# Preparation of a fused convolution and feed-forward kernel: fillers, transposes of W and the second half of the first convolution rearranged

**Profile.** One profiled execution on the slowest core, in us unless ns is written; L12 is line 12 of the kernel. 1 busy time (PEld: TensorE's weight loads), 2 busy tenths in 40 slices (PEclk: granted clock), 3 DMA queues, 4 the chain that ended last, 5 costly groups with the idle time before them and its releaser, 6 DMA issues.

```text
span 138.8 us, 2989 instructions
## 1 busy us (share of the span) xinstructions
PE 134.3 (97%) x1259; PEld 98.5 (71%) x1259; DVE 67.1 (48%) x97; ACT 29.1 (21%) x55; POOL 81.6 (59%) x63
## 2 busy tenths in 40 slices
PE   5999999999999999999999999999999999999992
PEld 4895555888567488886584688874855888888891
DVE  3389384647873281199351732693814423113231
ACT  2512900883000006033000027200000094000000
POOL 2000930199999999949997019978980089900000
PEclk9999999999999999999999999999999999999999
DMA  4999937889996558999226758621078388033043
GB/s 52 333 313 317 368 115 177 207 198 329 286 380 191 148 194 199 344 306 397 113 66 156 241 136 232 239 112 46 0 200 252 86 207 319 6 145 151 5 194 109
DMA packets 17334, 27.30 MB, mean 197 GB/s; under 512 B 1672, under 2 KB 6440, under 8 KB 17320
## 3 DMA queue, kind: packets, MB, share of 16 engines
q1 hardware_dynamic: 15024, 22.82, 54.6%
q10 hardware_dynamic: 2296, 4.28, 9.8%
HBM read 10.31 MB, written 8.39 MB: 135 GB/s over the span
## 4 chain that ended last, share of the span: by engine, by line
PE 97%; issue 1%; POOL 0%; DVE 0%; POOLq 0%
PE ps_y L453 64%; PE ps_conv L441 18%; PE ps_conv L466 3%; PE ps_conv L512 3%; PE ps_conv L517 3%; PE ps_y L441 2%; PE ps_y L491 1%; PE ps_y L479 1%; PE ps_y L487 0%; PE ps_conv L496 0%; DVE xp L426 0%; PE ps_y L473 0%; POOL ident L231 0%; PE ps_conv L484 0%; POOL ident L229 0%
## 5 line engine op out<-in xcount | busy, mean ns | idle before, releaser
L250 POOL TENSOR_TENSOR ct_lo<-ct,ct_hi 128x512 fp32r<-128x512 f32 x32 | 40.4, 1296 | 26.1 <-ACT ct_hi L285 26.1
L376 DVE TENSOR_TENSOR xp<-ps_y,xp 128x512 f32<-128x512 f32 x31 | 21.2, 684 | 40.8 <-PE ps_y L453 38.8
L245 POOL TENSOR_TENSOR xp<-xp,ffn_bias_rows 128x1024 f32<-128x1024 f32 x16 | 37.9, 2396 | 1.3 <-DVE xt L355 1.3
L453 PE MATMUL ps_y<-wt_hi,ct_hi 128*128 128x512 f32 (+1 forms) x132 | 35.3, 389 | 0.3 <-issue 0.3
L453 PE MATMUL ps_y<-wt_lo,ct_hi 128*128 128x512 f32 (+1 forms) x132 | 34.5, 383 | 0.0
L453 PE MATMUL ps_y<-wt_hi,ct_lo 128*128 128x512 f32 (+1 forms) x132 | 34.4, 383 | 0.0
L285 ACT CAST ct_hi<-ct 128x512 fp32r<-128x512 f32 x32 | 19.4, 622 | 69.8 <-DMA ct<-conv 69.0
L453 PEld LDWEIGHTS ps_y<-wt_hi,ct_hi 128*128 128x128 f32 x132 | 23.9, 188 | 10.0 <-issue 5.5
L453 PEld LDWEIGHTS ps_y<-wt_lo,ct_hi 128*128 128x128 f32 x132 | 24.4, 188 | 4.9
L453 PEld LDWEIGHTS ps_y<-wt_hi,ct_lo 128*128 128x128 f32 x132 | 24.4, 188 | 4.9
L441 PE MATMUL ps_conv<-xt,toep 32*32 32x512 f32 x672 | 25.6, 641 | 0.0
(11 more groups left out here) (46 smaller groups left out, 34.7 us busy)
## 6 DMA issues: line engine op xcount, KB each, us to landing
ct<-conv SPq DMA_DIRECT2D x64, 128.0 KB, 2.5
out_dram<-xp SPq DMA_DIRECT2D x15, 512.0 KB, 3.3
xp<-in_x_dram ACTq DMA_DIRECT2D x2, 2048.0 KB, 12.4
xp<-in_x_dram SPq DMA_DIRECT2D x2, 1040.0 KB, 8.8
xp<-in_x_dram SPq DMA_DIRECT2D x2, 1008.0 KB, 7.3
w_nat<-in_L_ffn_W_dram SPq DMA_DIRECT2D x4, 256.0 KB, 7.4
b_nat<-in_L_ffn_lora_B_dram SPq DMA_DIRECT2D x4, 64.0 KB, 6.7
a_nat<-in_L_ffn_lora_A_dram SPq DMA_DIRECT2D x1, 256.0 KB, 6.9
```

The lines of the kernel that those rows point to most:

```text
L245: nc.gpsimd.tensor_tensor(part, part, ffn_bias_rows[:].unsqueeze(1).to_broadcast([P, 2, M]), ALU.add).then_inc(xres_ready, 1)
L250: nc.gpsimd.tensor_tensor(ct_lo[:, o, :], ct[:, o, :], ct_hi[:, o, :].bitcast(F32), ALU.subtract).then_inc(lo_ready, 1)
L376: nc.vector.tensor_tensor(row, ps_y[:, n % QUADS, :], row, ALU.add).then_inc(y_ready, 1)
L453: mm = nc.tensor.matmul(ps_y[:, bank, cols], c[:, n % CG, lt * P:(lt + 1) * P], w[:, lt, cols], start=(lt == 0 and c is ct_hi and w is wt_hi),
```

**Timings so far.**

- time, median of 3 runs: 139.93 us (139.78 to 139.93)
- profiled execution, its own time: 140.54 us
- its span: 138.8 us
- PE busy: 134.3 us (97%)
- DVE busy: 67.1 us (48%)
- ACT busy: 29.1 us (21%)
- POOL busy: 81.6 us (59%)
- chain that ended last: PE 97%, issue 1%

**Reference program.**

```python
# x (128, 32, 512); conv weight (32, 8, 9); cond (128, 128); lora_A (8, 16, 512); lora_B (8, 512, 16); W (512, 512)
out = conv1d(x, weight, stride=1, pad=4, groups=4)               # N = 128, 32 channels, length 512
c   = out + einsum('nd,od->no', cond, c_weight)[:, :, None] + chan_bias[None, :, None]
h   = einsum('bsd,nrd->nbsr', c, lora_A)
y   = einsum('bsd,od->bso', c, W) + bias + einsum('nbsr,nor->bso', h, lora_B * (2 * lora_weights)[:, None, None])
return x + y
```

**Patch.** The fillers become matmuls of 512 columns into the banks of `ps_y` (six of them, for eight of 128 columns in `ps_conv`), and the small products of the preparation trade banks with them. The context bias of group 0 is made ahead of the convolution by one product, that of groups 1 to 3 after W is complete. ScalarE writes the bias of group 0 into the four banks of `ps_y`, and the second half of convolution 0 accumulates on it; VectorE and ScalarE then copy two banks each. W is transposed by `nc.tensor.transpose` into `ps_conv`, ahead of LoRA, which now goes to `ps_y`; ScalarE copies W to SBUF, VectorE adds LoRA to it and writes the sum to `ps_conv`. The convolution bias of groups 1 to 3 is evicted after the low parts of W. Left out of the diff here are the declarations of semaphores and two reads of taps that changed banks.

```diff
@@ -159,6 +165,9 @@
             if count > 0:
                 eng.wait_ge(s, count)
 
+        def evicted(n):
+            return QUADS * n - (QUADS // 2 if n >= HALVES else 0)
+
         def conv_banks(g, b):
             return ps_y if g == 0 and b == 1 else ps_conv
 
@@ -169,6 +178,9 @@
 
         def repeat_toep(copy, a):
             return copy(toep[a * SQ:(a + 1) * SQ], toep[0:SQ])
+
+        def take_preset(copy, a):
+            return copy(conv[:, 1, :, a * SQ:(a + 1) * SQ], ps_y[:, a, :].rearrange("p (w n) -> p w n", n=SQ))
 
         block = ctx.enter_context(nc.Block())
 
@@ -189,7 +201,9 @@
                          ).then_inc(x_left_in[1], LANDED)
 
             def move(g, b, channels):
-                sp.wait_ge(conv_ready, QUADS * (HALVES * g + b + 1))
+                sp.wait_ge(conv_ready, evicted(HALVES * g + b + 1))
+                if g == 0 and b == 1:
+                    sp.wait_ge(conv_ready_act, QUADS // 2)
                 for o in channels:
                     wait_for(sp, lo_ready, nth(g - 1, o + 1))
                     sp.dma_start(ct[b * P // 2:(b + 1) * P // 2, o, :], conv[o:P:CG, b, :, :]).then_inc(ct_in[o], LANDED)
@@ -287,17 +301,28 @@
             act.wait_ge(ident_ready, 1)
             nc.scalar.copy(act_scrap[:], ident[:, 0:1])
             act.wait_ge(cond_ps, 1)
-            nc.scalar.copy(cond_t[:], ps_y[:, 2, 0:P]).then_inc(cond_t_ready, 1)
+            nc.scalar.copy(cond_t[:], ps_conv[:, 2, 0:P]).then_inc(cond_t_ready, 1)
             act.wait_ge(ctxw_ps, 1)
             nc.scalar.copy(
                 ctxw_t[:].rearrange("d g (r o) -> d g r o", o=CG),
-                ps_conv[:, 2, 0:C].rearrange("d (g o) -> d g o", o=CG).unsqueeze(2).to_broadcast([P, GROUPS, ROWS, CG])
+                ps_y[:, 3, 0:C].rearrange("d (g o) -> d g o", o=CG).unsqueeze(2).to_broadcast([P, GROUPS, ROWS, CG])
             ).then_inc(cond_t_ready, 1)
             act.wait_ge(toep_dve, 1)
             for a in (2, 3):
                 repeat_toep(nc.scalar.copy, a).then_inc(toep_act, 1)
+            act.wait_ge(chan_ps, 1)
+            nc.scalar.copy(chan_rows[:], ps_conv[:, 0, 0:GROUPS]).then_inc(chan_rows_ready, 1)
+            act.wait_ge(bias_ps, 1)
+            act.wait_ge(chan_rows_ready, 1)
+            nc.scalar.add(conv_bias[:, 0, :], ps_conv[:, 3, 0:P], chan_rows[:, 0:1]).then_inc(bias_ready, 1)
             act.wait_ge(lw_ps, 1)
-            nc.scalar.mul(lw_scaled[:], ps_conv[:, 1, 0:1], LORA_SCALE).then_inc(lw_ready, 1)
+            nc.scalar.mul(lw_scaled[:], ps_conv[:, 2, 0:1], LORA_SCALE).then_inc(lw_ready, 1)
+            act.wait_ge(bits_ps, 1)
+            act.wait_ge(bias_ready, 1)
+            for a in range(QUADS):
+                nc.scalar.copy(ps_y[:, a, :].rearrange("p (w n) -> p w n", n=SQ),
+                               conv_bias[:, 0, a * SQ:(a + 1) * SQ].unsqueeze(1).to_broadcast([P, PER_BANK, SQ])
+                               ).then_inc(preset, 1)
             act.wait_ge(a_in, LANDED)
             act.wait_ge(lw_ready, 1)
             for lt in range(KT):
@@ -307,8 +332,14 @@
                 act.wait_ge(w_in[t], LANDED)
                 for lt in range(KT):
                     permute_l(nc.scalar.copy, w_perm[:, t, :], w_nat[:, t, :], lt).then_inc(w_perm_act, 1)
+            act.wait_ge(conv_ps, HALVES)
+            for a in range(QUADS // 2, QUADS):
+                take_preset(nc.scalar.copy, a).then_inc(conv_ready_act, 1)
             for lt in range(KT):
-                act.wait_ge(weff_ps, lt + 1)
+                act.wait_ge(wnat_ps, lt + 1)
+                nc.scalar.copy(wnat_t[:, lt, :], ps_conv[:, lt, :]).then_inc(wnat_ready, 1)
+            for lt in range(KT):
+                act.wait_ge(weff_ready, lt + 1)
                 nc.scalar.copy(wt_hi[:, lt, :], ps_conv[:, lt, :]).then_inc(wt_hi_ready, 1)
                 if lt == KT - 2:
                     c_hi(0, 0)
...
@@ -380,13 +411,6 @@
                                   chan_nat[:].unsqueeze(1).to_broadcast([GROUPS, ROWS, CG])).then_inc(chan_wide_ready, 1)
             turn(0, 0)
             turn(0, 1)
-            dve.wait_ge(chan_ps, 1)
-            nc.vector.tensor_copy(chan_rows[:], ps_y[:, 0, C:C + GROUPS]).then_inc(chan_rows_ready, 1)
-            dve.wait_ge(bias_ps, 1)
-            dve.wait_ge(chan_rows_ready, 1)
-            nc.vector.tensor_tensor(conv_bias[:], ps_y[:, 3, :].rearrange("p (g n) -> p g n", g=GROUPS),
-                                    chan_rows[:].unsqueeze(2).to_broadcast([P, GROUPS, N]), ALU.add
-                                    ).then_inc(bias_ready, 1)
 
             turn(0, 2)
             turn(0, 3)
@@ -395,11 +419,24 @@
                                 b_nat[:].rearrange("j i k r -> j k i r")).then_inc(bt_ready, 1)
             dve.wait_ge(bias_ready, 1)
             conv_evict(0, 0)
-            conv_evict(0, 1)
+            dve.wait_ge(conv_ps, HALVES)
+            for a in range(QUADS // 2):
+                take_preset(nc.vector.tensor_copy, a).then_inc(conv_ready, 1)
+            for lt in range(KT):
+                dve.wait_ge(wnat_ready, lt + 1)
+                dve.wait_ge(lora_ps, lt + 1)
+                nc.vector.tensor_tensor(ps_conv[:, lt, :], wnat_t[:, lt, :], ps_y[:, lt, :], ALU.add
+                                        ).then_inc(weff_ready, 1)
             for lt in range(KT):
                 dve.wait_ge(wt_hi_ready, lt + 1)
                 nc.vector.tensor_tensor(wt_lo[:, lt, :], ps_conv[:, lt, :], wt_hi[:, lt, :].bitcast(F32), ALU.subtract
                                         ).then_inc(wt_lo_ready, 1)
+            dve.wait_ge(bias_ps, 2)
+            dve.wait_ge(chan_rows_ready, 1)
+            nc.vector.tensor_tensor(conv_bias[:, 1:GROUPS, :], ps_y[:, 3, P:M].rearrange("p (g n) -> p g n", n=N),
+                                    chan_rows[:, 1:GROUPS].unsqueeze(2).to_broadcast([P, GROUPS - 1, N]), ALU.add
+                                    ).then_inc(bias_ready, 1)
+            dve.wait_ge(bias_ready, 2)
             for g in range(GROUPS - 1):
                 k = g + 1
                 y_out(g, 0)
...
@@ -440,7 +477,8 @@
                             rows = slice(a * SQ, (a + 1) * SQ)
                             mm = nc.tensor.matmul(banks[q * SQ:(q + 1) * SQ, a, :], toep[rows, g, k, :],
                                                   xt[rows, first:first + PER_BANK, :],
-                                                  start=(k == 0), stop=(k == REACH - 1))
+                                                  start=(k == 0 and n != 1), stop=(k == REACH - 1),
+                                                  skip_group_check=(n == 1))
                 mm.then_inc(conv_ps, 1)
 
             def products(n, bank, cols):
@@ -461,65 +499,78 @@
                 wait_for(pe, y_ready, n - QUADS + 1)
                 products(n, n % QUADS, slice(0, M))
 
-            def keep_busy(times):
-                for _ in range(times):
-                    nc.tensor.matmul(ps_conv[:, 0, 0:P], ident[:], ident[:], start=True, stop=True)
+            def mark_bank(bank):
+                return nc.tensor.matmul(ps_y[:, bank, :], ident[:], ident[:].unsqueeze(1).to_broadcast([P, KT, P]),
+                                        start=True, stop=True)
+
+            def context_bias(g, banks):
+                return nc.tensor.matmul(banks[:, 3, g * P:(g + 1) * P], ctxw_t[:, g, :], cond_t[:], start=True, stop=True)
 
             pe.wait_ge(ident_ready, 1)
-            keep_busy(WARM_UP)
+            mark_bank(0)
             pe.wait_ge(taps_in, LANDED)
-            nc.tensor.transpose(ps_y[0:CG * TAPS, 0, 0:C], taps[:], ident[0:C, 0:C]).then_inc(taps_ps, 1)
+            nc.tensor.transpose(ps_conv[0:CG * TAPS, 0, 0:C], taps[:], ident[0:C, 0:C]).then_inc(taps_ps, 1)
             pe.wait_ge(cond_in, LANDED)
-            nc.tensor.transpose(ps_y[:, 2, 0:P], cond_nat[:], ident[:]).then_inc(cond_ps, 1)
+            nc.tensor.transpose(ps_conv[:, 2, 0:P], cond_nat[:], ident[:]).then_inc(cond_ps, 1)
+            mark_bank(1)
             pe.wait_ge(taps_t_ready, 1)
             pe.wait_ge(pick_ready, 1)
             for k in range(REACH):
                 for s in range(WIN):
                     j = k * WIN + s
-                    mm = nc.tensor.matmul(ps_y[0:SQ, 1, j * C:(j + 1) * C], pick[:, k * WIN - s + WIN - 1, :], taps_t[:],
+                    mm = nc.tensor.matmul(ps_conv[0:SQ, 1, j * C:(j + 1) * C], pick[:, k * WIN - s + WIN - 1, :], taps_t[:],
                                           start=True, stop=True)
             mm.then_inc(toep_ps, 1)
-            keep_busy(1)
+            mark_bank(2)
             pe.wait_ge(ctxw_in, LANDED)
-            nc.tensor.transpose(ps_conv[:, 2, 0:C], ctxw_nat[:], ident[0:C, 0:C]).then_inc(ctxw_ps, 1)
-            keep_busy(2)
+            nc.tensor.transpose(ps_y[:, 3, 0:C], ctxw_nat[:], ident[0:C, 0:C]).then_inc(ctxw_ps, 1)
+            mark_bank(0)
+            pe.wait_ge(cond_t_ready, 2)
```

(66 more changed lines are left out.)

**Outcome.** Change in run time: +1.6%.

The changed kernel took 142.22 us (median of four runs, 141.97 to 143.37; a fifth took 141.61), against 139.93 us. The ratio is 1.0157, with a 95% interval of 1.0092 to 1.0221: slower by 1.6%. The profiled execution was the slowest of the four, 143.37 us with a span of 141.6 us.

A forecast was written before the change was run, and what follows sets the result against it. TensorE was taken to set the end, so the sum was when its gapless feed-forward stream starts: 0.4 (start-up) + 0.25 (up to first product) + 0.1 (last W cast) = 0.75 us earlier, giving 139.1 us, between 137.3 and 141.2.

The forecast's parts named there:

- The step that failed first: Start-up: the first three fillers lift TensorE's clock at about 8 us; convolution begins at about 12.9 instead of 11.5 us.
- a single likeliest case: Start-up: the clock rises at about 8 us, after three fillers; second half ends near 19.3 instead of 19.75, gain 0.4 us.
- No rise before the convolution: Start-up: fillers cost 12 x 0.9 us, convolution starts past 16 us, time about 142.5 us; slower overall had chance 0.24.
- the 0.35 that was to be gained behind the convolution: After the convolution: 0.25 us up to the first product, and 0.1 us from the last W cast trailing it less.
- A rise within the first two fillers: Start-up: the first two fillers already lift the clock, and the time is near 137.5 us; no chance of its own given.
- The second step that failed: Convolution 0 at the high clock: begins about 12.9 us, first half takes about 3.3, second half ends near 19.3 us.
- the part behind the convolution: From the convolution's end to the first product: 7.3 us for 7.55, through shorter W less two additions on the path.
- the wait for the last addition: Ahead of the first product: waiting for the last addition comes on the path, about 1.2 us.
- the copies of two engines: After the convolution: two engines copy the four banks in about 1.3 us where VectorE took 2.48, so LoRA does not wait.
- the first half of the convolution at the higher level: Convolution 0, first half: about 3.3 us instead of 5.0 once the clock is up.
- The 0.1 us that was to come behind the first product: Behind the first product: the last W cast trails it less than before, giving another 0.1 us.

**Why the prediction was wrong.**

**The main cause is the fillers: too many of them, too wide, ahead of the convolution.** The seven 512-column fillers alone, put into the kernel before, made it 1.7% slower (ratio 1.0168), as slow as the whole change (1.0157). The changed kernel without three of its seven took 139.52 us against 140.34 for the kernel before (ratio 0.9925; by the means of all executions the two are level, 140.23 and 140.33). With four wide fillers in both, the rest of the change is a gain of about 1.3 us (0.9925 against 1.0016; 0.6 us by the means).

| start-up, us by the chain of each profile | fillers in all | convolution 0 starts | first half ends | second half ends | product stream starts |
|---|---|---|---|---|---|
| before | 4.68 | 11.50 | 16.57 | 19.75 | 27.30 |
| changed, first profile | 11.40 | 16.44 | 19.77 | 22.95 | 30.07 |
| changed, second profile | 8.52 | 12.54 | 15.88 | 21.02 | 28.15 |
| changed, four fillers | 5.83 | 10.71 | 14.04 | 18.98 | 26.10 |
| before, with seven wide fillers | 8.65 | 13.85 | 17.18 | 21.24 | 28.79 |
| before, with four wide fillers | 7.70 | 14.76 | 18.09 | 21.26 | 28.81 |

**The step that failed first: the clock was to rise near 8 us and convolution to start at 12.9.** At the prices given, 0.9 us for a pass at the lower level and 0.45 at the higher, the fillers would have held TensorE for 6 x 0.9 + 6 x 0.45 = 8.1 us. In the first profile they held it for 11.40, and the 3.3 us between are nearly all of the 3.5 by which convolution is late (16.44 for 12.9). That profile has the rise near 13.8 us: passes of 0.85 to 1.0 us up to there, 0.43 to 0.48 behind. A second profile of the same kernel has the rise inside the second filler, near 5.3 us, and convolution at 12.54. So the instant is not fixed by the instructions, and a single likeliest case was the wrong form for this term: four executions, run one after the other, split into 141.16 and 141.26 on one side and 143.08 and 143.12 on the other.

Two other cases had been named. No rise before the convolution was to give 142.5 us, near what came, and that is luck: the level rose 2.6 us ahead of the convolution, too late to pay for 6.7 us more of fillers. With the first half at the lower level as well, the prediction's own prices give about 144 us (139.93, with 4.5 or more for a start past 16 instead of 11.5, less the 0.35 that was to be gained behind the convolution). A rise within the first two fillers was to give 137.5 us; the second profile is that case, and its execution took 141.26.

On this point the Trainium skill, "TensorE: Matmul & The Clock Gate", section "What's actually happening", says that the transition point varies by 500 ns either way. The two profiles of one kernel show 5.3 and 13.8 us, and the measurement decides. The page's matmuls follow one another without a break, where here small products stand between the fillers.

**A miscount: six fillers for seven.** One pair of passes more costs about 1.0 us at the higher level and 1.7 to 2.0 at the lower.

**The second step that failed: the two halves of the convolution were to take 6.4 us once the level is high.** In the first profile they take 6.51, as predicted. In the second, where the early rise did come and convolution started even earlier than predicted, they take 8.48, since the second half needs 5.14 us instead of 3.18. Weight loads stop for 1.9 us and matmuls for 1.0 us, and no semaphore event accounts for it. Without these two microseconds the stream would have started near 26.2, 1.1 us ahead of the kernel before, and such an execution would have come near 139.3 us (an estimate, 141.26 - 1.96), where the profiled execution of the kernel before took 140.54. With them it started at 28.15, 0.85 late, and took 141.26. So of the two profiled executions the one with the early rise loses its gain to the stop, and the one with the late rise loses it to the fillers. That all nine timed executions of the changed kernel (141.16 to 143.37 us) are slower for one of these reasons is argued from the two profiles, not shown.

The stop was seen in four profiles of four kernels, whose second half starts between 14.04 and 17.28 us, and was 0.07 to 1.01 us of matmuls and 1.0 to 1.9 us of weight loads long. It was not seen in three that start it at 18.09 us or later, nor in the kernel before (16.57 us). In all four it stands behind exactly 221 matmuls and 221 weight loads since the start, though 72, 78 or 84 matmuls into the second half, as the fillers and products ahead are more or fewer. And a 16 KB instruction packet had begun 2.1 to 2.9 us before the matmuls went on: between 15 and 15.5 us against 17.90 with four fillers, between 17 and 17.5 against 19.92 in the second profile of the changed kernel. In the kernel before it began between 15 and 15.5 us, and the 222nd matmul starts only at 18.36. The fixed count and the packet together read as TensorE waiting for its own instructions. No run moved the packet and nothing else, so this is well supported and not proven, and what decides when the packet starts stays open. Data in its way just then is not needed: with 1 MB of loads put off, no data packet ran from 15.5 to 17 us, and the instruction packet still began at 17 to 17.5.

**Right:** the part behind the convolution. Predicted were 7.3 us for 7.55, measured 7.12 and 7.13. W took 1.90 (predicted 1.8), LoRA 3.45 (3.6), the wait for the last addition about 0.85 (1.2), the context bias 0.94 (0.7), the copies of two engines 1.29 (1.3). Right too was the first half of the convolution at the higher level: 3.33 for 5.07 us. That gain of 1.7 us was bought with 3.8 us (second profile) or 6.7 us (first) more of fillers. The 0.1 us that was to come behind the first product shows in one profile of two: from the start of the stream to the end of the span it is 111.5 us before, 111.5 in the first profile and 111.35 in the second.

The range, 137.3 to 141.2, left the time out. Its upper end lay below the 142.5 us given for no rise ahead of the convolution.

**What to carry to other kernels.**

Work that is there to raise TensorE's clock is paid in full where TensorE itself is the path: add it up at the lower level first (0.85 to 1.0 us for each pass of 512 columns, and two passes for a filler), and set it against what it can return, here 1.7 us in the convolution and 0.5 us in the 24 small products of the taps (0.88 for 1.42 us). Where a filler also has a duty, as marking a bank here, run it once per bank and drop the repeats. If the gain hangs on when the clock rises, take several profiles and look at the spread of the timed runs before a mean is trusted.

**What the runs showed of the hardware.**

- The clock rose at 5.3 us in one execution and at 13.8 us in another of the same kernel; behind identical instructions the third filler took 1.05 or 2.01 us.
- It can fall again before it is used. After eight dense passes, the last of 592 ns, TensorE was busy for 1.77 us of the 4 us from 8 to 12, and the convolution from 12.5 to 15.5 us ran at a granted clock of 0.50 (1.2 of 2.4 GHz). That start-up returned nothing for its fillers: 141.83 us against 139.52 with the same four spread out.
- The printed clock can mislead in the start-up. The kernel before shows 1.00 from 11.4 to 13 us (`11.40:13.00 1.60, 1.60 (x33) 0.45 (x33) 1.60 (x2) 0.15 (x1) 0.00 (x0) 1.00 1.03 332`), where a convolution pass took 1057 ns; where the row did say 0.50, with the four fillers ahead of everything, passes took 1052 ns as well. The Trainium skill, "TensorE: Matmul & The Clock Gate", section "Seeing it yourself", warns that the trace's clock events have been unreliable and asks for a cross-check; this trace agrees, with passes of 1052 and of 587 ns, both at a printed 1.00, as the check.
- TensorE can stop with nothing in its semaphores to explain it: 1.01 us of matmuls and 1.9 us of weight loads inside a convolution that depends on nothing new. In four traces the stop came behind the 221st matmul and the 221st weight load, wherever these fell in the work, and 2.1 to 2.9 us behind the start of a 16 KB instruction packet.
